# Graph edge passes: a ring of 24 gathered chunks instead of 12, messages in place, engine programs written out; the score pass gathers into one array

## The edit

The ring of gathered chunks has 24 buffers, and a slot is free once the product of its chunk is done. The message is computed in the gathered buffer itself; the destination matrices have a ring of eight. The programs of TensorE, ScalarE and VectorE are written out for all 264 chunks, with waits on constants; the chunk's node tile is still read into registers, twelve at a time. In the score pass all 264 gathers go into one array without a wait, and one addition over the whole array follows the loop. The GCN and attention passes are changed in the same way as the GINE pass; the attention pass writes its weights' columns into the gathered buffer too.

```diff
+RING = 24
+HOTS = 8
...
+class Tiles:
+    def __init__(self, eng, g, name):
+        self.eng, self.g, self.now = eng, g, [None, None]
+        self.registers = [[eng.alloc_register(f"{name}_tile{b}_{u}") for u in range(U)] for b in range(2)]
+    def load(self, c):
+        if c % U == 0:
+            b = c // U % 2
+            self.eng.load(self.registers[b], self.g.chunk_tile[0:1, c:c + U])
+            self.now[b] = [self.eng.snap(r, min_val=0, max_val=T - 1) for r in self.registers[b]]
+    def of(self, c):
+        return bass.ds(self.now[c // U % 2][c % U], 1)
...
-def gather_loop(nc, pool, rows, table, got, gathered, freed):
+def gather_rows(nc, pool, rows, table, got, gathered, used):
     for c in range(EC):
-        u = c % U
-        if c >= U:
-            pool.wait_ge(freed, c + 1)
-        pool.indirect_dma_start(got[:, u, :], None, table,
-                                bass.IndirectOffsetOnAxis(ap=rows[:, c:c + 1], axis=0)).then_inc(gathered[u], 16)
+        if c >= RING:
+            pool.wait_ge(used, c - RING + 1)
+        pool.indirect_dma_start(got[:, c % RING, :], None, table,
+                                bass.IndirectOffsetOnAxis(ap=rows[:, c:c + 1], axis=0)).then_inc(gathered[c % RING], 16)
+def destination(nc, v, g, hot, c, agg_done, hot_ready):
+    if c >= HOTS:
+        v.wait_ge(agg_done, c + 1 - HOTS)
+    nc.vector.tensor_scalar(hot[:, c % HOTS, :], g.iota_free[:, :], g.dst[:, c:c + 1], None, ALU.is_equal).then_inc(hot_ready, 1)
...
 # gine_edges
-        got = ph.sb("got", [P, U, D])
-        hot = ph.sb("hot", [P, U, P])
-        msg = ph.sb("msg", [P, U, D])
+        got = ph.sb("got", [P, RING, D])
+        hot = ph.sb("hot", [P, HOTS, P])
...
+            for c in range(EC + 3):
+                if c < EC:
+                    if c >= 4:
+                        pe.wait_ge(summed, c - 3)
+                    nc.tensor.matmul(p_edge[c % 4][:, 0:D], g.attrs_t[:, c, :], w_a[:, :], start=True, stop=False)
+                    nc.tensor.matmul(p_edge[c % 4][:, 0:D], g.attrs_t[:, c, :], w_b[:, :], start=False, stop=True).then_inc(edge_done, 1)
+                if c >= 3:
+                    d = c - 3
+                    pe.wait_ge(hot_ready, d + 1)
+                    if d >= 4:
+                        pe.wait_ge(added, d - 3)
+                    pe.wait_ge(msg_ready, d + 1)
+                    for half in range(2):
+                        ins = nc.tensor.matmul(p_sum[d % 4][:, half * P:(half + 1) * P], got[:, d % RING, half * P:(half + 1) * P],
+                                               hot[:, d % HOTS, :], start=True, stop=True)
+                    ins.then_inc(agg_done, 1)
...
-            with act.Fori(0, EC // U) as i:
-                for u in range(U):
-                    act.wait_ge(agg_done, i * U + (u + 1))
-                    act.wait_ge(summed, i * U + (u + 1 + U))
-                    nc.scalar.activation(msg[:, u, :], got[:, u, :], ACT.Relu).then_inc(msg_ready, 1)
+            for c in range(EC):
+                act.wait_ge(summed, c + 1)
+                nc.scalar.activation(got[:, c % RING, :], got[:, c % RING, :], ACT.Relu).then_inc(msg_ready, 1)
...
+            tiles = Tiles(v, g, ph.name)
+            for c in range(EC + LAG):
+                if c < EC:
+                    tiles.load(c)
+                    destination(nc, v, g, hot, c, agg_done, hot_ready)
+                    v.wait_ge(edge_done, c + 1)
+                    v.wait_ge(gathered[c % RING], 16 * (c // RING + 1))
+                    nc.vector.tensor_tensor(got[:, c % RING, :], got[:, c % RING, :], p_edge[c % 4][:, 0:D], ALU.add).then_inc(summed, 1)
+                if c >= LAG:
+                    d = c - LAG
+                    if d:
+                        v.wait_ge(added, d)
+                    v.wait_ge(agg_done, d + 1)
+                    a = acc[:, tiles.of(d), :, :].rearrange("p a h n -> p (a h n)")
+                    nc.vector.tensor_tensor(a, a, p_sum[d % 4][:, 0:D], ALU.add).then_inc(added, 1)
+            v.drain()
...
 # edge_scores
-        got = ph.sb("got", [P, U, HD])
+        got = ph.sb("got", [P, EC, HD])
...
-            gather_loop(nc, pool, g.hrow, src_table, got, gathered, got_used)
+            for c in range(EC):
+                pool.indirect_dma_start(got[:, c, :], None, src_table,
+                                        bass.IndirectOffsetOnAxis(ap=g.hrow[:, c:c + 1], axis=0)).then_inc(gathered[c % U], 16)
...
-                    nc.vector.tensor_reduce(s[:, some, :], picked[:, some, :, :].rearrange("p u r h -> p u h r"), AX.X, ALU.add)
-                    v.drain()
-                    for u in range(b * G, (b + 1) * G):
-                        v.wait_ge(gathered[u], i * 16 + 16)
-                        v.sem_inc(turn, 1)
-                    nc.vector.tensor_tensor(scores[:, bass.ds(i * U + b * G, G), :], s[:, some, :], got[:, some, :], ALU.add)
-                    v.drain()
-                    v.sem_inc(got_used, G)
+                    nc.vector.tensor_reduce(scores[:, bass.ds(i * U + b * G, G), :], picked[:, some, :, :].rearrange("p u r h -> p u h r"),
+                                            AX.X, ALU.add)
+            v.drain()
+            for u in range(U):
+                v.wait_ge(gathered[u], 16 * (EC // U))
+            nc.vector.tensor_tensor(scores[:, :, :], scores[:, :, :], got[:, :, :], ALU.add)
```

More of the change, by code:

```diff
@@ L30 @@
 LAG = 4
+RING = 24
+HOTS = 8
 LN_EPS = 1e-5
-assert EP * EJ == E and EC * P >= E + T * (P - 1) and EC % U == 0 and U % G == 0
+assert EP * EJ == E and EC * P >= E + T * (P - 1) and EC % U == 0 and U % G == 0 and EC % RING == 0 and HOTS % G == 0
 class Phase:
@@ L604, in tiles_of @@
     return [eng.snap(r, min_val=0, max_val=T - 1) for r in registers]
-def gather_loop(nc, pool, rows, table, got, gathered, freed):
-    for c in range(EC):
-        u = c % U
-        if c >= U:
-            pool.wait_ge(freed, c + 1)
-        pool.indirect_dma_start(got[:, u, :], None, table,
-                                bass.IndirectOffsetOnAxis(ap=rows[:, c:c + 1], axis=0)).then_inc(gathered[u], 16)
+class Tiles:
[9 more added lines that the diff above has]
+        return bass.ds(self.now[c // U % 2][c % U], 1)
+def tiles_of(eng, g, registers, i):
+    eng.load(registers, g.chunk_tile[0:1, bass.ds(i * U, U)])
+    return [eng.snap(r, min_val=0, max_val=T - 1) for r in registers]
+def gather_rows(nc, pool, rows, table, got, gathered, used):
+    for c in range(EC):
+        if c >= RING:
[6 more added lines that the diff above has]
+    nc.vector.tensor_scalar(hot[:, c % HOTS, :], g.iota_free[:, :], g.dst[:, c:c + 1], None, ALU.is_equal).then_inc(hot_ready, 1)
 def add_loop(nc, v, g, ph, each, add):
@@ L645, in add_loop @@
     v.drain()
-def lagged(eng, ahead, behind, lag):
-    def one_pass(i):
-        for u in range(U):
[L652 to L660, removed]
 def gine_edges(nc, g, table, edge_w, acc):
@@ L676, in gine_edges @@
         loaded, split = ph.sem("loaded"), ph.sem("split")
-        gathered = [ph.sem(f"gathered{u}") for u in range(U)]
+        gathered = [ph.sem(f"gathered{u}") for u in range(RING)]
         edge_done, summed, msg_ready, hot_ready = ph.sem("edge_done"), ph.sem("summed"), ph.sem("msg_ready"), ph.sem("hot_ready")
@@ L685, in _ @@
                 sp.dma_start(ew[q * ED:(q + 1) * ED, :], edge_w).then_inc(loaded, 16)
-            for s in (summed, agg_done, added, msg_ready):
-                sp.sem_inc(s, U)
         @block.gpsimd
         def _(pool):
-            gather_loop(nc, pool, g.src, table, got, gathered, msg_ready)
+            gather_rows(nc, pool, g.src, table, got, gathered, agg_done)
         @block.tensor
@@ L696, in _ @@
             pe.wait_ge(split, 1)
[L698 to L713, removed]
@@ L715, in _ @@
-            lagged(pe, edge, aggregate, 3)
+            for c in range(EC + 3):
[14 more added lines that the diff above has]
+                    ins.then_inc(agg_done, 1)
@@ L1382, in gcn_edges @@
     with Phase(nc, "gcn") as ph:
-        got = ph.sb("got", [P, U, D])
-        hot = ph.sb("hot", [P, U, P])
+        got = ph.sb("got", [P, RING, D])
+        hot = ph.sb("hot", [P, HOTS, P])
         p_sum = [ph.ps(f"p_sum{b}", [P, 512]) for b in range(BANKS)]
         hot_ready, agg_done, added = (ph.sem(s) for s in ("hot_ready", "agg_done", "added"))
-        gathered = [ph.sem(f"gathered{u}") for u in range(U)]
+        gathered = [ph.sem(f"gathered{u}") for u in range(RING)]
         block = ph.block()
-        @block.sync
@@ L1391, in _ @@
-        def _(sp):
-            sp.sem_inc(agg_done, U)
-            sp.sem_inc(added, U)
         @block.gpsimd
         def _(pool):
-            gather_loop(nc, pool, g.src, table, got, gathered, agg_done)
+            gather_rows(nc, pool, g.src, table, got, gathered, agg_done)
         @block.tensor
         def _(pe):
[L1402 to L1411, removed]
+            for c in range(EC):
+                if c >= BANKS:
```

(98 more changed lines are left out.)

## What the kernel has to compute

```python
# four GINE layers
e = edge_attr @ eW + eb
m = jax.nn.relu(x[src] + e)
agg = jax.ops.segment_sum(m, dst, num_segments=N)

# relational attention, one layer
scores = einsum(h_src, attn_src) + einsum(h_dst, attn_dst)   # then leaky relu, exp(scores - max of the destination)
msg = h_all[edge_type, src] * w[..., None]
out = jax.ops.segment_sum(msg, dst, num_segments=n)

# GCN, three times
msg = norm[:, None] * h[src]
agg = jax.ops.segment_sum(msg, dst, num_segments=n)
```

## The kernel as it stood

| | us |
|---|---|
| median of 3 runs | 6227.6 (6225.72 to 6239.36) |
| the profiled execution's own time | 6231.12 |
| its span in the profile | 6229.6 |
| busy: PE / PE weight load | 3509.3 / 2929.2 |
| busy: DVE / ACT / POOL | 2738.0 / 933.2 / 2553.2 |

### One profiled run, no edit

How to read it: one execution, slowest core, us unless ns; L and a number is a source line. 1 busy time by engine, 2 the same in 40 slices (tenths; PEclk the granted TensorE clock), 3 DMA queues, 4 the chain that set the end, 5 groups by cost and what they waited for, 6 DMA issues and landing times. The chain is left out here.

```text
span 6229.6 us, 82293 instructions
## 1 busy us (share of the span) xinstructions
PE 3509.3 (56%) x18807; PEld 2929.2 (47%) x18808; DVE 2738.0 (44%) x8170; ACT 933.2 (15%) x2389; POOL 2553.2 (41%) x2784
## 2 busy tenths in 40 slices
PE   0266656756666624665655557455655298355373
PEld 0255555545545514453542236445555287345362
DVE  4455555555555571223525651444444311444213
ACT  0122222222222201111001112100000133000020
POOL 1255355445535602455106631266466100565202
PEclk9878778878778767776556768776666599677697
DMA  3222222222222205211002228433333298333484
GB/s 93 81 82 83 62 84 82 63 84 81 78 70 83 82 19 166 52 49 23 1 0 86 86 69 275 136 90 89 84 90 87 75 317 280 90 90 80 131 251 149
DMA packets 415643, 618.71 MB, mean 99 GB/s; under 512 B 127843, under 2 KB 308744, under 8 KB 415048
## 3 DMA queue, kind: packets, MB, share of 16 engines
q0 software_dynamic: 127008, 318.58, 18.2%
q1 hardware_dynamic: 276450, 297.45, 15.0%
q10 hardware_dynamic: 12096, 1.73, 0.2%
HBM read 539.85 MB, written 83.07 MB: 100 GB/s over the span
## 5 line engine op out<-in xcount | busy, mean ns | idle before, releaser
L615 POOL DMA_INDIRECT gine_got<-gine_table,src x1056 | 999.9, 947 | 994.3 <-ACT gine_msg L724 423.5
L711 PE MATMUL gine_p_sum<-gine_hot,gine_msg 128*128 128x128 f32 x4224 | 897.7, 349 | 599.5 <-DVE gine_hot L741 334.8
L711 PEld LDWEIGHTS gine_p_sum<-gine_hot,gine_msg 128*128 128x128 f32 x4224 | 760.5, 253 | 736.9 <-ACT gine_msg L724 562.8
L615 POOL DMA_INDIRECT gcn_got<-gcn_table,src x792 | 749.2, 946 | 512.4 <-issue 196.5
L1409 PE MATMUL gcn_p_sum<-gcn_hot,gcn_got 128*128 128x128 f32 x3168 | 661.0, 384 | 514.9 <-issue 210.3
L1409 PEld LDWEIGHTS gcn_p_sum<-gcn_hot,gcn_got 128*128 128x128 f32 x3168 | 597.8, 286 | 578.0 <-issue 317.6
L745 DVE TENSOR_TENSOR gine_got<-gine_got,gine_p_edge 128x256 f32<-128x256 f32 x1056 | 439.1, 416 | 655.0 <-remote 434.8
L724 ACT ACTIVATE gine_msg<-gine_got 128x256 f32<-128x256 f32 x1056 | 439.8, 417 | 1275.5 <-DVE gine_got L745 911.7
L1427 DVE TENSOR_TENSOR gcn_acc<-gcn_acc,gcn_p_sum 128x256 f32 x792 | 332.8, 420 | 560.9 <-PE gcn_p_sum L1409 216.4
L752 DVE TENSOR_TENSOR stack_acc<-stack_acc,gine_p_sum 128x256 f32 x1056 | 437.5, 414 | 3.0 <-DVE stack_acc L752 0.5
L615 POOL DMA_INDIRECT attend_got<-h_table,hrow x264 | 259.1, 981 | 387.8 <-SPq L51 247.5
(11 more groups left out here) (373 smaller groups left out, 4050.6 us busy)
## 6 DMA issues: line engine op xcount, KB each, us to landing
ffn_w<-in_L_ffn_W SPq DMA_DIRECT2D x76, 1024.0 KB
ffn_w<-in_L_ffn_w SPq DMA_DIRECT2D x60, 1024.0 KB, 6.2
ffn_w<-in_L_ffn_w SPq DMA_DIRECT2D x92, 512.0 KB
gine_got<-gine_table,src POOLq DMA_INDIRECT x1056
h_table<-score_rows SPq DMA_DIRECT2D x15, 1024.0 KB
ffn_b<-in_L_ffn_b SPq DMA_DIRECT2D x114, 128.0 KB, 6.8
gcn_got<-gcn_table,src POOLq DMA_INDIRECT x792
gine_table<-ln_rows SPq DMA_DIRECT2D x8, 768.0 KB, 4.0
```

What stands on the lines that cost most here:

```text
L615: pool.indirect_dma_start(got[:, u, :], None, table, bass.IndirectOffsetOnAxis(ap=rows[:, c:c + 1], axis=0)).then_inc(gathered[u], 16)
L711: ins = nc.tensor.matmul(p_sum[u % 4][:, half * P:(half + 1) * P], msg[:, u % U, half * P:(half + 1) * P], hot[:, u % U, :], start=True, s ...
```

## On the chip

About level: a run takes 0.45% more time than it did.

The changed kernel takes 6259.2 us (median of 10 executions, 6243.9 to 6272.0) against 6230.3 us of the kernel before: ratio 1.0045, 95% interval 1.0033 to 1.0057. It is slower by 0.45%; about 480 us of gain had been forecast. The profiled execution took 6260.2 us, its span is 6258.7 us.

What follows compares the result with a forecast made beforehand. Gathered-chunk supply was taken to bound the edge passes. Blocked time of 350 us (message), 160 (weighted), 60 (attention) and 60 (score) made at most 630 us; 480 expected back gave 5750 us, range 5560 to 6090.

Steps and rivals of the forecast that it cites:

- 480 us of gain: Whole kernel: the part expected back of an upper sum of 630 us of GpSimd's blocked time, giving 5750 us.
- GpSimd's supply of gathers: Edge passes: gathered chunks bound them, 0.947 us per gather plus 0.30 us to the next, 1.25 us per chunk.
- the 330 us of that floor: Each edge pass: its least time if gathers follow one another at 1.25 us per chunk.
- GpSimd's blocked time: Idle beyond issue gaps and stage wait: 350 us in four message passes, 160 in three weighted ones, 60 in attention.
- The step that failed: First pass: seventh sum's 16.1 us lateness exceeds the 15 us twelve issues cover; twenty-four chunks would cover 30 us.
- in bursts: Edge passes: bursty landings, with TensorE at lower clock about as slow per chunk as gathers, reduce 630 us to 480.
- a gain of 60 us: Score pass: 60 us counted of 130 us (209 idle less 79), because PE and ScalarE work remains there.
- The way to the other side: Strongest counter-case: lateness follows the queue, the ring moves the wait, fetching adds cost; about 6330 us; slower had chance 0.11.
- the 1 us per 20 chunks on each engine: Counter-case: time lost fetching some 60,000 more written-out instructions beside the gathers.

## Afterwards

### Why the prediction was wrong

The prediction was 480 us of gain, and the kernel became 29 us slower. The main cause of the measured outcome: while GpSimd issues indirect gathers back to back, the other engines' instruction streams almost stand still, and the change lets GpSimd issue all 264 gathers of the score pass in one run. That pass went from 472 to 613 us. It is shown three ways. With the score pass alone put back the kernel takes 6117.4 us, 1.7% less than the kernel before, where the whole change is 0.45% slower. With at most four gathers in flight in that pass nothing changes (ratio 1.0056 to the kernel before), so it is no queue of transfers. With an iota (a 0.25 us GpSimd operation that fills a tile with counting numbers) after each gather of that pass, waited for, and no other difference, the pass takes 440 us and the ratio is 0.974. The larger part of the miss lies elsewhere: the other passes were to give most of the 480 us, and gave 107.

- The prediction said that GpSimd's supply of gathers bounds the edge passes, at 1.25 us each, and that GpSimd's blocked time (idle time beyond 0.30 us per gather, taken as 570 us without the score pass, by the trace 577) is what a deeper ring gives back. No pass with a ring came near the 330 us of that floor, and the blocked time was not plain loss: the consumers, that is the engines that use the gathered chunks, caught up in it. With 24 slots it only fell from 577 to 408 us, and with 12 slots and all else as changed it is 413. A GINE pass went from 417 us of gathers and 13 us of tail (from the last gather to the last addition) to 386 and 21; with 12 slots it is 386 and 9, and the kernel is 1.0% faster than with 24. Ring depth bought nothing.

- The step that failed is the reading of one row: VectorE's sum for the seventh chunk began 16.1 us after its gather, with the releaser given as "remote", and was taken for a gather that landed late. With a bound of four gathers in flight GpSimd itself had seen the eighth chunk land by about 302.7 us, and VectorE added to it at 325.86. A gather lands within the 5 us of four issues; the waiting engine was late. The trace of the kernel before held this already: the packets of that seventh gather had ended at 298.6, the median landing is 2.4 us after the gather's start, and VectorE resumed at 312.40, inside the 2.56 us pause of GpSimd. Nor did landings come in bursts, as was said in taking 480 us instead of 630.

- The score pass was put down as a gain of 60 us, out of the 130 us of GpSimd's idle time less its issue gaps. It is a loss of 141 us. The sign failed with the same step: to let GpSimd run free was counted as relief.

- The gain of 92 us in the four GINE passes is real, and so are 20 us in the attention pass; the GCN passes lost 5. It does not come from depth, since twelve slots keep it and add to it. What is left are the written-out programs, the constant waits and the message in place, from which the prediction expected nothing. The page counts 70596 instructions against 82293, so the consumers may simply have fewer to get through between two pauses of GpSimd; that reason was not tested, and which of these parts gives how much was not tried.

- The way to the other side had been said as: the late landing follows the queue, the ring only moves the wait, and some 60,000 more written-out instructions must be fetched, 6330 us. The ring did only move the wait, but not for the reason given: no gather landed late. The price was wrong too, and that 6330 lies nearer the measured 6259 than the forecast is in part luck. Instruction packets rose from 89 to 255 on the page, and the written-out GINE passes still fell from 430 us to 407 with 24 slots and to 395 with twelve, so fetching cost less than the rest of the change saved; the 1 us per 20 chunks on each engine that the prediction charged for it is shown by no run. The Trainium skill, "Runtime: NRT & Kernel Launch", section "Instruction fetch mechanics", says that each engine fetches the next block of its program while it executes the current one, and that the cost is mostly hidden. The GINE passes, which got faster with their programs written out, do not contradict that.

- What stays open is what the engines share with GpSimd's descriptor writing. It reaches TensorE, VectorE and ScalarE alike, in matmuls without a semaphore too, and it is not DMA bandwidth (12 GB/s). Every execution here was recorded by the profiler, so whether the recording of events has a part in it was not tested. The Trainium skill, "SBUF — State Buffer", section "Who interferes with whom", says of the ports of the on-chip memory that VectorE and GpSimd share one pair under an exclusive lock, and that TensorE and ScalarE never wait on anyone. Here TensorE did 160 matmuls in 343 us and ScalarE 14 operations, against 1376 and 127 in the next 270 us, so such a lock between VectorE and GpSimd cannot be the whole of it.

### What to carry to other kernels

Before a buffer ring is deepened, look at what the waiting engine does when the producer stops: if it resumes in the producer's pauses and not at landings, more slots only make the producer's runs longer. A bound on transfers in flight tests this cheaply, because the issuing engine then bears witness to the landing. Where many indirect gathers are issued from GpSimd, leave gaps: 0.25 us of other work per gather, or 2.7 us after eight, made a pass of 613 us one of 430 to 440 us. That pays where GpSimd would run free; in passes where it waits for slots anyway, the same gap gave 5 us of 407 in a GINE pass and cost 7 us of 393 in a GCN pass and 23 us of 395 in the attention pass.

### What the runs showed of the hardware

- Back-to-back indirect gathers from GpSimd (128 rows, one in 1.25 to 1.30 us, of 32 bytes or 1 KB) slow the other engines' instruction streams after the first ten to fourteen. In the score pass a matmul of 0.59 us started every 2.8 us, and VectorE did 39 operations in 343 us.
- A rate of one in 1.51 us does not, nor do runs of eight gathers with 2.7 us between them: 345 VectorE operations in 402 us beside 264 gathers, and 403 in 431 us. Rates and runs in between were not measured.
- The starved stretch also goes with a lower clock of TensorE: granted 0.51 of full speed in the 343 us, 97% of it at 1.2 of 2.4 GHz, while TensorE was busy for 44 us; granted 0.73 with the gaps, where TensorE was busy for 250 us of 402.
- A gather was complete within the 5 us of the next four issues, through the whole score pass (32 bytes a row) and for the 28 gathers without a pause that open a GINE pass (128 KB each). By the DMA packets the median from the gather's start to its landing is 2.0 us in the score pass and 2.4 us in the first GINE pass, the same with or without the engines' freezes.
